# A two-layer decoder kernel on eight cores: loads placed elsewhere in SP's order, two casts moved from VectorE to ScalarE, and the second layer's attention heads grouped by chunk

## The chip, the cores and the metric

The kernel is one program for all eight cores of a Trainium2 chip; each core has one of eight sequences of 100 rows, with all weights for itself. It is written by hand: each engine has its list of instructions, and semaphores order them. The metric is the time of the slowest core in us, the median of several runs.

## The reference, cut

```python
x = ln(x + L0_attn(x)); x = ln(x + L0_xattn(x, ctx)); x = ln(x + L0_ffn(x))      # x: 100 x 256 on each core
x = ln(x + L1_attn(x)); x = ln(x + L1_xattn(x, ctx)); x = ln(x + L1_ffn(x))
# L0_attn: h = ln(x)*w + b; q, k, v = h @ qkv_w.T + qkv_b; softmax over channels; @ proj_w.T + proj_b + x
# L0_xattn: 16 heads of 16 with rotary q and k, each row sees the 65 rows of ctx up to its own
def L0_ffn(x):                       # 8 experts of 352, top 2; a shared expert of 704
    scores = softmax(x @ gate_w.T); w = scores * in_top2
    out = sum_e w[:, e] * (silu(x @ gate_e.T) * (x @ up_e.T)) @ down_e.T
    return out + sigmoid(x @ sgate.T) * (silu(x @ sg.T) * (x @ su.T)) @ sd.T
def L1_attn(x):                      # 8 heads of 64, keys and values from a latent of 64
    q = x @ Wq.T; lat = x @ Wkv_down.T; k = lat @ Wk_up.T; v = lat @ Wv_up.T
    return softmax(q @ k.T / 8) @ v @ Wo.T
# L1_xattn: gelu(x @ ctx.T) @ ctx;  L1_ffn: sigmoid(xr @ W_r) * (relu(xk @ W_k)**2 @ W_v)
```

## The kernel before

The six blocks follow each other; within a block rows or channels lie on the partitions and each product is one short group of matmuls into one of eight PSUM banks. `ln` of block n gives X[n + 1]: VectorE takes statistics (bn_stats, bn_aggr), ScalarE makes 1/deviation by a logarithm and an exponential, VectorE scales. `to_channels` turns a block's input (TensorE transposes), ScalarE and VectorE copy the halves to SBUF.

**The expert block** is the long one. Its ten units (eight experts, the shared one in two) each have gate/up weights "gu" (128 x 1408) and down weights "dn" (128 x 768). A product in full precision is made of three in fp32r, so each loaded weight `u_raw` is split: `u_hi` is a cast, `u_lo` the difference. `ACT_HI`, `DVE_LO` and `POOL_LO` say who splits what, and when; before the change VectorE casts gu 3 and dn 0 ahead of the norm's statistics (L940, called at the end of the first layer's cross attention). A unit u on TensorE: `gate_up(u)` (12 products), `hidden_to_channels(u - 1)` (3 transposes, L555), `down(u - 2)` (9 products). ScalarE has silu(u), the copy hidT_hi of unit u - 1 and the casts of `ACT_HI[u]`, in that order; VectorE has hid(u), hidT_lo and its own `DVE_LO[u]`. There are six slots for weights. SP issues twelve loads (`FIRST_LOADS`), and eight (`RELOADED`) each when its slot is free: gu u waits until up(u - 6) is done (semaphore up_ps), dn u until down(u - 6) (down_done).

**Weights of the second layer** lie where early weights of the first were, so their loads wait for v0_ps, k1_ps and k1_ready. Before, wkd, wq, wku and wvu are issued behind the load of gu 9, and wo with all loads of the last two blocks behind dn 8, so ahead of dn 9.

**Second attention.** y3 is less its mean when it is turned, and scaled by 1/deviation later (`turned_scale` brings 1/deviation to the channels, `scale`). Four chunks of 128 channels hold two heads each. Group j has the heads in half j of each chunk, so its scores S2[j] need all four chunks of q2T and k2T; both groups have four exponentials each on ScalarE with the maximum as bias.

`keep_warm` issues bf16 products of zeros whose result nobody reads.

Of the kernel before, what the change touches and what calls it, by code (L numbers as in the profile page):

```python
# [18 lines left out]
ALU = mybir.AluOpType  # L19
# [4 lines left out]
SK = 361  # L24
# [49 lines left out]
L1_AFTER, L1_OUT_AFTER = ("gu", 9), ("dn", 8)  # L74
# [22 lines left out]
def build(nc, I_, out):  # L97
    ctx = ExitStack()
    with ctx:
# [55 lines left out]
        mean3_neg = sb("mean3_neg", [P, 1])  # L155
        first_row = sb("first_row", [P, S])
# [62 lines left out]
        B = [ctx.enter_context(nc.psum_tensor(f"bank{i}", [P, 512], F32)) for i in range(8)]  # L219
# [28 lines left out]
        s2_ps, s2_exp, e2T_ps, e2T_act, e2T_dve = sems("s2_ps s2_exp e2T_ps e2T_act e2T_dve")  # L248
# [28 lines left out]
        def down_of(part, slot):  # L277
# [8 lines left out]
                "scores2": B[5]}  # L286
# [3 lines left out]
        LAT, Q2, K2, V2, S2, E2T = B[3], (B[4], B[0]), (B[5], B[1]), B[6], (B[0], B[3]), (B[1], B[2])  # L290
# [3 lines left out]
        NORM_OF = [X[0][0:S], Y1[0:S, 0:D], y2[0:S], y3[0:S], Y4[0:S, 0:D], Y5[0:S, 0:D], last[0:S]]  # L294
# [5 lines left out]
        def _(sp):  # L300
# [26 lines left out]
            for part, u in FIRST_LOADS:  # L327
                load_part(part, u)
            for part, u in RELOADED:

# [5 lines left out]
                if (part, u) == L1_AFTER:  # L336
                    sp.wait_ge(v0_ps, KC)
                    sp.wait_ge(k1_ps, KC)
                    sp.wait_ge(k1_ready, KC)
                    load(wkd[:], "wkd", ld_l1)  # L340
                    load(wq[:], "wq", ld_l1)
                    load(wku[:], "wku", ld_l1)
                    load(wvu[:], "wvu", ld_l1)
                if (part, u) == L1_OUT_AFTER:
                    load(wo[:], "wo", ld_wo)
                    sp.dma_start(cT[:, :, S:SK], I_["cT"][:, :, S:SK]).then_inc(ld_f, 16)
                    whole = FC - 1
# [888 lines left out]
```

## Time and profile before

| | |
|---|---|
| median of 3 runs | 106.36 us (105.26 to 107.17) |
| profiled execution | 106.1 us, span of its slowest core 104.3 us |
| spans of the cores 0 to 7 | 99.7, 103.4, 104.3, 101.8, 103.4, 103.4, 101.0, 101.8 us |
| busy in the span (core 2) | TensorE 87%, weight loads 71%, VectorE 57%, ScalarE 57%, POOL 39% |
| DMA | 16.74 MB, mean 161 GB/s |

All times in the rows are from the span's start of one execution. The profile cuts the span into 40 slices of 2.6 us. PE is TensorE, PEld its weight loads, DVE VectorE, ACT ScalarE, POOL GpSimd, SPq and ACTq the queues' issue. A row's end in square brackets is the idle time of the engine before it and what ended it.

### The profile page before, as it was taken

The page shows a single profiled execution, that of the slowest core. Times are in us where ns is not written, and L with a number is a line of the kernel's source. Part 1 is how long each engine was busy: PE and PEld are TensorE (multiplying, and loading weights), DVE is VectorE, ACT ScalarE, POOL GpSimd, SP SyncE. Part 2 cuts the span into 40 slices and gives each one's busy share as a digit, 9 for nine tenths or more (in the row PEclk, how much of TensorE's full clock was granted, in tenths as well). Part 3 has the DMA queues.
Part 4 walks back from the last instruction along what each step waited for, and adds up shares of the span by engine and source line. Part 5 has one row for each costly group of instructions (what it writes and reads, how often), then busy time and mean ns, then how long its engine had stood idle before and what let it go on. Part 6 is the DMA issues. An engine that isn't in the chain of part 4 may idle for free.

```text
span 104.3 us, 1610 instructions; the slowest of 8 cores (99.7 to 104.3 us)
## 1 busy us (share of the span) xinstructions
PE 90.6 (87%) x573; PEld 74.0 (71%) x573; DVE 59.1 (57%) x130; ACT 59.8 (57%) x131; POOL 41.1 (39%) x43
## 2 busy tenths in 40 slices
PE   6889999999983999999999999749799999995910
PEld 2266977859932999999999999639398476671800
DVE  5411534486498647598779998061232741646551
ACT  3311766979523795997988651264422721678660
POOL 2100099999998989664999000000000000000000
PEclk9999999999997559999999999995899999999999
DMA  2989999999997108879999996000000000000001
GB/s 64 169 261 308 279 280 317 311 345 327 315 307 248 48 0 272 255 203 349 268 251 252 358 315 243 29 0 0 0 0 6 0 0 0 0 0 0 0 0 39
DMA packets 7166, 16.74 MB, mean 161 GB/s; under 512 B 1248, under 2 KB 3061, under 8 KB 7160
## 3 DMA queue, kind: packets, MB, share of 16 engines
q1 hardware_dynamic: 6872, 16.32, 50.7%
q10 hardware_dynamic: 288, 0.34, 1.7%
q8 instruction: 4, 0.07, 0.2%
q14 instruction: 2, 0.02, 0.0%
HBM read 16.55 MB, written 0.10 MB: 160 GB/s over the span
## 4 chain that ended last, share of the span: by engine, by line
PE 71%; DVE 13%; issue 5%; DMA 4%; ACT 3%; SPq 1%; DVEq 0%
PE bank L366 49%; DMA row_qk<-in_bias_qk 4%; DVE u_hi L940 3%; PE bank L479 3%; PE bank L555 2%; PE bank L484 2%; DVE stats L913 2%; PE bank L379 2%; PE bank L382 2%; PE bank L641 2%; PE bank L657 1%; PE bank L667 1%; PE bank L376 1%; ACT e L810 1%; DVE x L922 1%
## 5 line engine op out<-in xcount | busy, mean ns | idle before, releaser
L724 POOL TENSOR_TENSOR u_lo<-u_raw,u_hi 128x704 fp32r<-128x704 f32 (+1 forms) x17 | 31.3, 1864 | 4.2 <-ACT u_hi L744 3.6
L744 ACT ACTIVATE u_hi<-u_raw 128x768 fp32r<-128x768 f32 (+1 forms) x17 | 17.9, 1091 | 5.3 <-DMA u_raw<-in_units 5.3
L1013 DVE TENSOR_TENSOR u_lo<-u_raw,u_hi 128x768 fp32r<-128x768 f32 (+1 forms) x11 | 15.2, 1397 | 0.0
L366 PE MATMUL bank<-u_hi,x2T_hi 128*100 128x352 f32 x40 | 14.2, 356 | 0.0
L366 PE MATMUL bank<-u_hi,x2T_lo 128*100 128x352 f32 x40 | 14.0, 349 | 0.0
L366 PE MATMUL bank<-u_lo,x2T_hi 128*100 128x352 f32 x40 | 13.9, 349 | 0.0
L402 PE MATMUL bank<-warm 128*128 128x512 bf16 x33 | 10.9, 450 | 0.9 <-POOL epsb L684 0.9
L1070 DVE SCALAR_TENSOR_TENSOR hid<-bank,wtm,sg 100x352 f32<-100x352 f32 x10 | 5.8, 579 | 8.2 <-issue 5.0
L366 PE MATMUL bank<-u_hi,hidT_hi 128*100 128x256 f32 x30 | 9.7, 322 | 0.0
L366 PE MATMUL bank<-u_hi,hidT_lo 128*100 128x256 f32 x30 | 9.1, 304 | 0.0
L366 PE MATMUL bank<-u_lo,hidT_hi 128*100 128x256 f32 x30 | 9.0, 301 | 0.0
L366 PEld LDWEIGHTS bank<-u_hi,x2T_hi 128*100 128x100 f32 x40 | 7.4, 185 | 0.1
L366 PEld LDWEIGHTS bank<-u_lo,x2T_hi 128*100 128x100 f32 x40 | 7.4, 184 | 0.1
L366 PEld LDWEIGHTS bank<-u_hi,x2T_lo 128*100 128x100 f32 x40 | 7.3, 182 | 0.1
L402 PEld LDWEIGHTS bank<-warm 128*128 128x128 bf16 x33 | 3.5, 115 | 5.0 <-issue 2.3
L855 ACT ACTIVATE hidT_hi<-bank 128x300 fp32r<-128x300 f32 x10 | 4.2, 420 | 3.8 <-PE bank L555 3.7
L849 ACT ACTIVATE sg<-bank,rstd 100x352 f32<-100x352 f32 x10 | 5.5, 548 | 1.4 <-PE bank L366 1.4
L555 PE MATMUL bank<-consts,hid 100*128 100x100 f32 x30 | 4.3, 250 | 2.2 <-DVE hid L1070 2.2
L737 ACT ACTIVATE lnv<-mv,epsb 100x1 f32<-100x1 f32 x7 | 2.1, 294 | 7.2 <-DVE mv L918 7.2
L810 ACT ACTIVATE e<-bank,maxs 100x100 f32<-100x100 f32 x20 | 5.0, 355 | 1.6 <-DVE maxs L989 1.6
L366 PEld LDWEIGHTS bank<-u_hi,hidT_lo 128*100 128x100 f32 x30 | 5.5, 183 | 0.0
L366 PEld LDWEIGHTS bank<-u_hi,hidT_hi 128*100 128x100 f32 x30 | 5.4, 181 | 0.1
(209 smaller groups left out, 179.3 us busy)
## 6 DMA issues: line engine op xcount, KB each, us to landing
u_raw<-in_units SPq DMA_DIRECT2D x10, 704.0 KB, 8.8
u_raw<-in_units SPq DMA_DIRECT2D x10, 384.0 KB, 13.6
wq<-in_wq SPq DMA_DIRECT2D x1, 512.0 KB, 7.3
wo<-in_wo SPq DMA_DIRECT2D x1, 512.0 KB, 11.3
cT<-in_cT SPq DMA_DIRECT2D x1, 261.0 KB, 8.6
qkv_w<-in_qk_w ACTq DMA_DIRECT2D x1, 256.0 KB, 4.5
qkv_w<-in_qk_w SPq DMA_DIRECT2D x1, 256.0 KB, 5.2
qkv_w<-in_v_w SPq DMA_DIRECT2D x1, 256.0 KB, 5.4
```

Of the source, the lines that this page charges most:

```text
L366: done = mm(dst, a, b, start=start and n == 0, stop=stop and n == len(pairs) - 1)
L402: mm(IDLE[stage][:], warm[:].broadcast_to([P, P]), warm[:].broadcast_to([P, 512]), start=True, stop=True)
L479: mm(bank, q1r[:, c], k1blk[:, u], start=False, stop=True).then_inc(s1_ps, 1)
L555: t = T(HIDT[u % 2][:, c * S:(c + 1) * S], hid[0:S, u % 2, chunk(c)], ident[0:S, 0:S])
L724: G.tensor_tensor(u_lo[slot][:, piece], u_raw[slot][:, piece], u_hi[slot][:, piece].bitcast(F32), ALU.subtract).then_inc(u_split[part, u % ...
L744: A(u_hi[u % SLOTS][:, cols], u_raw[u % SLOTS][:, cols], ACT.Copy).then_inc(u_split[part, u % SLOTS], 1)
L810: a = A(e[0:S, u, h], bank[0:S, h * S:(h + 1) * S], ACT.Exp, bias=maxs[0:S, row, h:h + 1])
L849: A(sg[0:S, u % 2], GATE[u % 2][0:S, 0:I], ACT.Silu, scale=rstd[0:S, 2:3]).then_inc(silu_ready, 1)
L855: A(hidT[0][:, u % 2], group(HIDT[u % 2][:, 0:IC * S]), ACT.Copy).then_inc(hidT_hi, 1)
L940: V.tensor_copy(u_hi[u % SLOTS][:, cols], u_raw[u % SLOTS][:, cols]).then_inc(u_split[part, u % SLOTS], 1)
L1013: V.tensor_tensor(u_lo[slot][:, cols], u_raw[slot][:, cols], u_hi[slot][:, cols].bitcast(F32), ALU.subtract).then_inc(u_split[part, u % SL ...
L1070: V.scalar_tensor_tensor(out=hid[0:S, u % 2, 0:I], in0=UP[u % 2][0:S, 0:I], scalar=wtm[0:S, w:w + 1], in1=sg[0:S, u % 2], op0=ALU.mult, op ...
```

## The change

- **Start**: the row of q/k biases is loaded ahead of SP's half of the q/k weights; TensorE adds the bias rows ahead of the transposes of x, with 5 + 1 idle products in place of 9.
- **Loads**: wkd, wq, wku, wvu and wo come between `FIRST_LOADS` and `RELOADED`; the loads of the last two blocks come behind all of `RELOADED`.
- **Casts**: dn 0 is cast on ScalarE after the first half of gu 2, gu 3 on ScalarE behind the table load for silu. VectorE casts nothing more.
- **Norm 3**: ScalarE's copy of y3 / -256 goes to an SBUF tile `shrunk`; the statistics are taken from it as soon as the mean is there, with the logarithm's scale making up for 256 squared; the centred y3 is made from it too. 1/deviation comes before ScalarE's copy of xT, and `turned_scale` before the latent product.
- **Second attention**: q and k are made by pairs of chunks; group g has the four heads of chunks 2g and 2g + 1, the two halves of the rows write to two neighbouring banks, one maximum reads both banks (PSUM is now one tensor of eight banks). Group 0 keeps four exponentials; group 1 is shifted by its maximum on VectorE and has one exponential. Heads, values and rows of wo are indexed to fit.

```diff
@@ sync
             load(X[0][0:S], "x", ld_x)
-            sp.dma_start(qkv_w[:, 1, 0:2 * D], I_["qk_w"][:, 1]).then_inc(ld_q, 16)
             sp.wait_ge(cleared, 1)
             load(row_qk[0:1], "bias_qk", ld_bqk)
+            sp.dma_start(qkv_w[:, 1, 0:2 * D], I_["qk_w"][:, 1]).then_inc(ld_q, 16)
...
             for part, u in FIRST_LOADS:
                 load_part(part, u)
+            sp.wait_ge(v0_ps, KC)
+            sp.wait_ge(k1_ps, KC)
+            sp.wait_ge(k1_ready, KC)
+            load(wkd[:], "wkd", ld_l1)
+            load(wq[:], "wq", ld_l1)
+            load(wku[:], "wku", ld_l1)
+            load(wvu[:], "wvu", ld_l1)
+            load(wo[:], "wo", ld_wo)
             for part, u in RELOADED:
...
                 load_part(part, u)
-                if (part, u) == L1_AFTER:
-                    sp.wait_ge(v0_ps, KC)
-                    sp.wait_ge(k1_ps, KC)
-                    sp.wait_ge(k1_ready, KC)
-                    load(wkd[:], "wkd", ld_l1)
-                    load(wq[:], "wq", ld_l1)
-                    load(wku[:], "wku", ld_l1)
-                    load(wvu[:], "wvu", ld_l1)
-                if (part, u) == L1_OUT_AFTER:
-                    load(wo[:], "wo", ld_wo)
-                    sp.dma_start(cT[:, :, S:SK], I_["cT"][:, :, S:SK]).then_inc(ld_f, 16)
...
+            sp.dma_start(cT[:, :, S:SK], I_["cT"][:, :, S:SK]).then_inc(ld_f, 16)
+            whole = FC - 1
+            sp.dma_start(cN[:, 0:whole], I_["cN"][0:whole * P].rearrange("(f p) d -> p f d", p=P)).then_inc(ld_f, 16)
+            sp.dma_start(cN[0:FROWS[-1], whole], I_["cN"][whole * P:SK]).then_inc(ld_f, 16)
+            load(wr[:], "wr", ld_r)
+            load(wk[:], "wk", ld_r)
+            load(wv[:], "wv", ld_r)
@@ tensor
-            keep_warm(0, 9)
-            pe.wait_ge(ld_c, 16)
-            to_channels(0, X[1])
+            keep_warm(0, 5)
             pe.wait_ge(filled, SET_ONES)
             pe.wait_ge(ld_bqk, 16)
             for i in range(2):
                 row_added(QK0[i][0:S, 0:D], row_qk[:, i * D:(i + 1) * D], True)
+            keep_warm(0, 1)
+            pe.wait_ge(ld_c, 16)
+            to_channels(0, X[1])
...
             to_channels(3, y3, y3_ready, 1)
-            keep_warm(3, 1)
+            turned_scale(3)
...
+            for g in range(G2):
+                for m in (2 * g, 2 * g + 1):
+                    done = product(Q2[g][:, m % 2 * S:(m % 2 + 1) * S], [(wq[:, k, chunk(m)], xT[:, k]) for k in range(KC)])
+                done.then_inc(q2_ps, 1)
+                if g == 0:
+                    pe.wait_ge(lat_ready, 1)
+                for m in (2 * g, 2 * g + 1):
+                    done = product(K2[g][:, m % 2 * S:(m % 2 + 1) * S], [(wku[:, chunk(m)], latT[:])])
+                done.then_inc(k2_ps, 1)
+            for g in range(G2):
+                pe.wait_ge(q2_ready, g + 1)
+                pe.wait_ge(k2_ready, g + 1)
+                for i in range(2):
+                    for half in range(2):
+                        part, c = slice(half * D1, (half + 1) * D1), 2 * g + i
+                        product(banks[0:S, S2[g] + half, i * S:(i + 1) * S], [(q2T[part, c], k2T[part, c])]).then_inc(s2_ps, 1)
@@ scalar
             half_split_hi("gu", 2, 0)
+            split_hi("dn", 0)
             turned_copied(E1T[3], 3, e1T_ps, e1T_act)
...
             nc.scalar.preload_act_table_set("silu_and_others")
+            split_hi("gu", 3)
...
-            A(y3[0:S], ACC[0:S, 0:D], ACT.Copy, scale=-1.0 / D, accum_out=mean3_neg[0:S]).then_inc(mean3_ready, 1)
+            A(shrunk[0:S], ACC[0:S, 0:D], ACT.Copy, scale=-1.0 / D, accum_out=mean3_neg[0:S]).then_inc(mean3_ready, 1)
             act.wait_ge(mean3_ready, 1)
-            A(y3[0:S], ACC[0:S, 0:D], ACT.Identity, bias=mean3_neg[0:S]).then_inc(y3_ready, 1)
+            A(y3[0:S], shrunk[0:S], ACT.Identity, bias=mean3_neg[0:S], scale=-float(D)).then_inc(y3_ready, 1)
+            inverse_deviation(3, D)
             chunk_copied(3, 0)
-            inverse_deviation(3)
...
-            for j in range(G2):
-                exponentials(S2[j], j, G1 + j, s2_exp)
+            act.wait_ge(s_max, G1 + 1)
+            for n in range(QH):
+                a = A(e[0:S, 0, n], banks[0:S, S2[0] + n // 2, n % 2 * S:(n % 2 + 1) * S], ACT.Exp, bias=maxs[0:S, G1, n:n + 1])
+            a.then_inc(s2_exp, 1)
+            act.wait_ge(s2_shifted, 1)
+            A(e[0:S, 1], e[0:S, 1], ACT.Exp).then_inc(s2_exp, 1)
@@ vector
             context_of(1)
-            split_hi("gu", 3)
-            split_hi("dn", 0)
             dve.wait_ge(y2_copied, 1)
...
-            dve.wait_ge(y3_ready, 1)
-            V.bn_stats(stats[0:S, 3], y3[0:S]).then_inc(ln_st, 1)
+            dve.wait_ge(mean3_ready, 1)
+            statistics(3)
             chunk_copied(3, 1)
-            aggregated(3)
...
-            for j in range(G2):
-                less_maximum(S2[j], j, G1 + j, s2_ps)
+            for g in range(G2):
+                dve.wait_ge(s2_ps, QH * (g + 1))
+                V.tensor_reduce(maxs[0:S, G1 + g].rearrange("p (b h) -> p b h", b=2), scores2(g), X_AXIS, ALU.max, negate=True).then_inc(s_max, 1)
+            dve.wait_ge(s_max, G1 + G2)
+            V.tensor_tensor(four_heads(e[0:S, 1]), scores2(1), four_heads(maxs[0:S, G1 + 1].unsqueeze(2).broadcast_to([S, QH, S])),
+                            ALU.add).then_inc(s2_shifted, 1)
```

## Rows read from the trace of the kernel before

**Rows 1.** The page: span, clock by slice, DMA rate by slice, POOL's costliest group.
```profile
span 104.3 us, 1610 instructions; the slowest of 8 cores (99.7 to 104.3 us)
...
PEclk9999999999997559999999999995899999999999
...
GB/s 64 169 261 308 279 280 317 311 345 327 315 307 248 48 0 272 255 203 349 268 251 252 358 315 243 29 0 0 0 0 6 0 0 0 0 0 0 0 0 39
...
L724 POOL TENSOR_TENSOR u_lo<-u_raw,u_hi 128x704 fp32r<-128x704 f32 (+1 forms) x17 | 31.3, 1864 | 4.2 <-ACT u_hi L744 3.6
```

**Rows 2.** The cores: span and mean granted clock of TensorE.
```profile
core 0: 99.7 us, clock 0.986
...
core 2: 104.3 us, clock 0.951
```

**Rows 3.** The chain of waits of core 2: start, length, what.
```profile
29.07 3.65 DVE u_hi L940 x2
...
33.65 6.91 PE bank L366 x26
...
44.29 1.93 PE bank L366 x12
...
65.73 2.88 issue
```

**Rows 4.** Timeline of core 2, 0 to 10 us: start, length, instruction.
```profile
1.60 0.27 SPq L302 DMA_DIRECT2D row_qk<-in_bias_qk  x1
...
5.22 0.42 PE L376 MATMUL bank<-consts,x 100*128 100x100 f32 x2 [0.31 <-DVE x L922]
...
6.06 1.08 PE L382 MATMUL bank<-row_qk,first_row 128*100 128x256 f32 x4 [0.42 <-DMA row_qk<-in_bias_qk]
...
7.41 1.89 PE L366 MATMUL bank<-qkv_w,xT 128*100 128x256 f32 x8
```

**Rows 5.** Timeline of core 2, ScalarE, 14 to 76 us.
```profile
25.37 0.83 ACT L750 ACTIVATE u_hi<-u_raw 128x704 fp32r<-128x704 f32 x1
...
31.27 0.40 ACT L835 ACTIVATE x2T_hi<-bank 128x100 fp32r<-128x100 f32 x2 [0.40 <-PE bank L376]
...
35.10 1.28 ACT L843 ACT_TABLE_LOAD   x1
...
36.84 2.10 ACT L744 ACTIVATE u_hi<-u_raw 128x1408 fp32r<-128x1408 f32 x2
```

**Rows 6.** The same view: a single cast of gate/up weights (gu 7).
```profile
46.83 1.37 ACT L744 ACTIVATE u_hi<-u_raw 128x1408 fp32r<-128x1408 f32 x1
```

**Rows 7.** Windows of core 0: length, busy by engine (PE, PEld, DVE, ACT, POOL), clock, DMA.
```profile
33.60:40.00 6.40, 6.40 (x44) 6.18 (x43) 3.95 (x19) 5.94 (x10) 6.23 (x5) 1.00 0.51 156
...
64.00:74.00 10.00, 7.51 (x57) 6.02 (x56) 3.98 (x11) 5.26 (x12) 0.00 (x0) 1.00 0.00 0
```

**Rows 8.** The same windows of core 2.
```profile
33.60:40.00 6.40, 6.36 (x24) 6.17 (x25) 3.82 (x16) 5.06 (x10) 6.01 (x5) 0.54 0.15 40
...
64.00:74.00 10.00, 7.78 (x48) 7.11 (x47) 3.00 (x5) 3.51 (x6) 0.00 (x0) 0.83 0.07 28
```

**Rows 9.** Timelines of core 2's SP queue, ScalarE and TensorE around unit 9.
```profile
57.40 0.61 SPq L306 DMA_DIRECT2D u_raw<-in_units  x1
...
67.24 0.84 ACT L744 ACTIVATE u_hi<-u_raw 128x768 fp32r<-128x768 f32 x1 [4.06 <-DMA u_raw<-in_units]
...
69.25 0.48 PE L555 MATMUL bank<-consts,hid 100*128 100x100 f32 x3 [2.22 <-DVE hid L1070]
```

**Rows 10.** Timeline of core 2, 73 to 93 us: the second layer's attention.
```profile
77.07 0.25 ACT L874 ACTIVATE scale<-bank 128x100 f32<-128x100 f32 x1 [0.90 <-PE bank L395]
...
79.51 1.09 PE L366 MATMUL bank<-k2T,q2T 64*100 64x100 f32 x13
...
80.49 1.05 DVE L989 TENSOR_REDUCE maxs<-bank 100x4 f32<-100x400 f32 x2 [1.72 <-PE bank L366]
...
81.10 1.99 ACT L810 ACTIVATE e<-bank,maxs 100x100 f32<-100x100 f32 x8 [1.29 <-DVE maxs L989]
```

More of the change, by code:

```diff
@@ L155, in build @@
         mean3_neg = sb("mean3_neg", [P, 1])
+        shrunk = unused_copy
         first_row = sb("first_row", [P, S])
@@ L218, in build @@
         om = sb("om", [P, 2, KC])
-        B = [ctx.enter_context(nc.psum_tensor(f"bank{i}", [P, 512], F32)) for i in range(8)]
+        banks = ctx.enter_context(nc.psum_tensor("banks", [P, 8, 512], F32))
+        B = [banks[:, i] for i in range(8)]
         ld_x, ld_c, ld_bqk, ld_rows, ld_q, ld_v, ld_k, ld_b, ld_pw, ld_rope, ld_xv, ld_xq, ld_mask = sems(
@@ L293, in build @@
         KK, R, Y6 = (B[1], B[2]), B[3], B[4]
-        NORM_OF = [X[0][0:S], Y1[0:S, 0:D], y2[0:S], y3[0:S], Y4[0:S, 0:D], Y5[0:S, 0:D], last[0:S]]
+        NORM_OF = [X[0][0:S], Y1[0:S, 0:D], y2[0:S], shrunk[0:S], Y4[0:S, 0:D], Y5[0:S, 0:D], last[0:S]]
         block = ctx.enter_context(nc.Block())
@@ L614, in _ @@
             residual(Y4[0:S, 0:D], X[4][0:S])
[L615 removed]
+            keep_warm("turned2", 2)
             transposes(E2T[1], 1, s2_exp, e2T_ps)
@@ L621, in values2 @@
                 pe.wait_ge(e2T_act if j else e2T_dve, 1)
-                for c in range(QC):
-                    done = product(C2[j][0:S, c * w:(c + 1) * w], [(eT[0:S, j, c], v2a[0:S, 2 * c + j])])
+                for n in range(QH):
+                    head = 2 * (2 * j + n % 2) + n // 2
+                    done = product(C2[j][0:S, n * w:(n + 1) * w], [(eT[0:S, j, n], v2a[0:S, head])])
                 done.then_inc(c2_ps, 1)
@@ L639, in _ @@
                 for i in range(2):
-                    c = 2 * j + i
-                    done = mm(Y4[0:S, 0:D], a2T[:, c], wo[:, c], start=False, stop=(c == QC - 1))
+                    done = mm(Y4[0:S, 0:D], a2T[:, 2 * j + i], wo[:, 2 * i + j], start=False, stop=(j == G2 - 1 and i == 1))
             done.then_inc(y4_ps, 1)
@@ L935, in norm @@
                 V.tensor_scalar_mul(X[n + 1][0:S], less_mean[0:S], rstd[0:S, n:n + 1]).then_inc(ln_out, 1)
-            def split_hi(part, u):
-                dve.wait_ge(ld_u[part, u % SLOTS], 16 * use(u))
-                cols = COLUMNS[part]
-                V.tensor_copy(u_hi[u % SLOTS][:, cols], u_raw[u % SLOTS][:, cols]).then_inc(u_split[part, u % SLOTS], 1)
             def chunk_copied(n, k):
@@ L1101, in _, with scores2, four_heads @@
                                        op0=ALU.mult, op1=ALU.mult).then_inc(q2_ready, 1)
-            for j in range(G2):
-                less_maximum(S2[j], j, G1 + j, s2_ps)
+            def scores2(g):
+                return banks[0:S, S2[g]:S2[g] + 2, 0:2 * S].rearrange("p b (h s) -> p b h s", s=S)
+            def four_heads(ap):
+                return ap.rearrange("p (b h) s -> p b h s", b=2)
+            for g in range(G2):
[4 more added lines that the diff above has]
+                            ALU.add).then_inc(s2_shifted, 1)
             dve.wait_ge(filled, SET_V2)
```

38 lines of the change are left out of this document (7 added, 31 removed).

## The prediction

> **What bounds the kernel now.** I read the page first: the span is 104.3 us and TensorE's granted clock has two dips, in slices 13 to 15 and 28 to 29, the first together with a pause of the DMA (48 and 0 GB/s in slices 14 and 15), the second after the DMA's end [rows 1]. The cores differ by 4.6 us, and the order of the spans follows their mean clock: core 0 at 0.986 takes 99.7, core 2 at 0.951 takes 104.3 [rows 2]. The metric is the slowest core, so I work on core 2 and use core 0 as the same program without dips. The windows confirm that use: between 33.6 and 40.0 us core 2 was granted 0.54 on average (so mostly 1.2 GHz) and core 0 1.00 (2.4 GHz); between 64 and 74 us 0.83 and 1.00 [rows 7, 8].
>
> The chain of waits then says what precedes each dip [rows 3]. The first: 3.65 us in two casts on VectorE, after which the statistics of the second norm, then the low halves x2T_lo, and only then TensorE's router products; they begin at 33.65, and TensorE had been fed thinly since 30 us. The second: 2.88 us in which nothing on the chain runs, then hid of unit 9. Its cause is seen on ScalarE: the cast of the down weights of unit 9 waited 4.06 us for the load, and that load was issued only at 57.40, behind the seven loads that SP issues after the load of unit 8's down weights; silu(9) stands behind this cast in ScalarE's order, and TensorE idled 2.22 us [rows 9]. In between TensorE sets the pace: the twelve gate/up products of a unit take 1.93 us at full clock [rows 3]. The rest (start, second layer's attention, two last blocks) is one chain of short dependent steps.
>
> **The change part by part**, on core 2's span.
>
> (a) Start. Before, the 256 KB second half of the q/k weights is issued ahead of the row of q/k biases, which is issued at 1.60 and released TensorE at 6.06; four row products took 1.08, the doubling followed, and the q/k products started at 7.41 [rows 4]. Now the small row is first and the large load some 0.5 to 0.6 us later; the row products stand ahead of the transposes of x. At the 169 to 261 GB/s of slices 2 and 3 [rows 1], 262 kB less in front is 1.0 to 1.5 us, so an estimate of 4.7 to 4.9 for the row's landing; four row products to 5.7, one filler product to 6.0, transposes (before at 5.22, when nothing else held them) at 6.0, xT about 0.9 later as before, q/k products at about 6.95: a gain of 0.45. Bounds: if the row landed before 4.0, the transposes start at 5.2 as before and the products at 6.3, a gain of 1.1; if it came as late as before, the transposes now wait behind it, and the loss is 0.3. The row is nearest to the middle. The load moved back lands at 7.0 at the latest, which the same number covers. Filler products fall from nine to six, so TensorE idles about 1.7 us from 3.0; I leave the clock at full there.
>
> (b) No casts on VectorE. The cast of dn 0 goes to ScalarE after half of gu 2: about 0.84 (the size of dn 9's, [rows 9]); it sits at 26.2 to 27.05, where ScalarE was idle before eT of group 3 behind the half cast of 25.37 [rows 5]. Cost 0 to 0.1. The cast of gu 3 (1.37 us, the size of gu 7's [rows 6]) goes behind the table load for silu. With VectorE free the statistics can begin when y2 is copied, 30.9 instead of 32.64; x2T_lo must still wait for x2T_hi (31.27 plus two copies) and ends at 31.95 instead of 33.6. The router products and unit 0 start 1.6 us earlier. What is late next: ScalarE. Its chain maximum, exponentials, table load (ended 36.38, [rows 5]) also moves 1.65 us, to 34.7, but then the cast takes 1.37, and silu(0) starts at 36.05 instead of 36.39. At full clock TensorE has finished units 0 and 1's gate/up at 36.1 and waits until hid(0) at 37.25: a new idle time of 1.15, then some 0.5 before unit 1's hid because two casts of 2.1 us in sum (at 36.84 in [rows 5]) precede silu(1). Against the old kernel at full clock (units 0 and 1 from 33.9 to 37.8) the gain at this point is only 0.25. Behind the moved cast queue silu(0) and all later casts; POOL waits for it (gu 3's low halves, now 36.0 to 39.4) and is needed for unit 3 at about 41, so this is covered by 1.5 us; if it were not, each us is paid in full. Bounds: a gain of 0.6, if the later ScalarE steps of units 1 and 2 find slack, to a loss of 0.2, if the cast of dn 0 makes eT late.
> The trace has each VectorE cast about as long as a POOL subtraction (1.86 on average, [rows 1]): 3.65 for 2176 columns [rows 3]. The Trainium skill, VectorE: DVE Perf Modes, section on the perf-mode tier table, gives an fp32 copy within SBUF 2x speed, 1227 ns for 2048 elements, by which these two would be about 1.3 us (an estimate from that page). By it the move to ScalarE (2.2 us) would lose time; by the row it wins. The page SBUF — State Buffer, section SBUF: two separate sides, has VectorE's two-port modes and GpSimd hold a shared port pair exclusively, with which the trace agrees.
>
> (c) The first half clock. On core 2 the 24 products of units 0 and 1 and the last two of the router lie on the chain for 6.91 us; two units at full clock take 3.86, the router's two some 0.3, and 0.2 is latency that stays [rows 3]. Without the fall: minus 2.5. The windows say the same from the other side: 6.4 us at 0.54 have lost 2.9 [rows 8]. I take it that it goes: the thin stretch ahead of it shortens from about 3.7 to 2.0 us.
>
> (d) Loads. The five second-layer loads (1.38 MB) are now issued before the reloads. SP waits first for v0_ps, k1_ps and k1_ready, all there by 17 us, and is idle until up_ps of unit 0; so nothing it is moved past is late at issue. In the queue they follow the first twelve loads, whose last lands at about 35, and run into the pause of 48 and 0 GB/s [rows 1]; at 300 GB/s they end at 38.5 to 39, gu 6 (721 kB, issued about 34) at about 41. ScalarE wants it at about 42. Cover 1 us. dn 9 is now issued when unit 3's down part is done, about 50.5, and needed at about 62; with the 9.8 us that it took from issue to use before [rows 9], it is there. So TensorE's wait of 2.22 goes, with 0.1 around it: minus 2.3. cT, cN and the last block's weights follow and are wanted 20 us later.
>
> (e) The second half clock. Ten us at 0.83 have lost 1.7 [rows 8], of which 0.1 may lie in idle time: minus 1.6. Core 0 shows that the fall is no part of the program [rows 7].
>
> (f) Second layer's attention. Statistics of y3 start about 0.5 us earlier, on the shrunk copy, and 1/deviation comes ahead of xT's copy on ScalarE; scale, which ended the wait of latT at 77.07 to 77.32, would be there at 76.3, while xT slips 0.35 later. TensorE is then busy: latent, q, k of both halves, scores from about 79.35 instead of 79.51, but the first four heads are complete after 8 products (0.54) instead of at 80.45. First maximum 80.1 instead of 80.49; exponentials of the first four 80.7; for the second four one shift on VectorE (0.57 each, as the maximum) and one pass of 0.54 on ScalarE replace four, ready 82.4 instead of 83.09 (81.10 and 1.99) [rows 10]. VectorE's copy of v stands behind the shift and the first eT copy behind that, so of 0.7 only 0.4 reaches the first transposes; I take minus 0.5 with what the banks may give. Bounds: 0 to minus 1.0.
> The score products of one half of the rows follow each other every 68 ns (13 in 1.09 with the tail, [rows 10]); now halves alternate and go to different banks. TensorEngine Tiling (Array Packing) in the Trainium skill, section Key Properties, says tiles on different rows run in parallel; by that the eight would take 0.27, and the sum would be 0.27 less. No run so far shows it.
>
> **Sum**: -0.45 -0.25 -2.5 -2.3 -1.6 -0.5 = -7.6, so core 2 at 96.7. Core 0, without (c) and (e): 99.7 - 3.5 = 96.2 [rows 2]. Both ways agree within 0.5. The profiled execution took 106.1 us for a span of 104.3, 1.8 around it: 98.5. The median of the runs, 106.36, is 0.26 above it: 98.8, and as the slowest of eight counts, I round up: **98.9**.
>
> **Rivals.**
> R1: A clock fall stays on some core. For it: core 2 fell twice [rows 8], the first time after a wait of only about 1.3 us in a thin stretch, (b) makes a new idle of 1.15 plus 0.5 at the same place, and the start has 1.7. Against: core 0 had the same gaps and no fall, and part of units 0 and 1 at half clock would hide in ScalarE's wait. Price 1.6 as in (e) to 2.5 as in (c): 100.5 to 101.4. Chance 0.27.
> R2: The loads placed in the pause make gu 6 late. At 200 GB/s from 34.6 the five and gu 6 end at 45, 3 us after ScalarE wants it, plus a fall of 1.5: 103.4. The busy slices show 203 to 358 [rows 1]. Chance 0.06.
> R3: Slower than before: the same mechanism as a collapse. It decides when more than 7.5 us are lost at gu 6, that is below (1.38 + 0.72 MB) over 15.6 us = 134 GB/s in the pause; time 107 and more. No busy slice is near. Chance 0.02.
> R4: The change doesn't do what it says at the tail: dn 9 stays late because the queue has as many bytes as before; (d) and (e) missing, 102.8. Against it are 11 us between issue and need. Chance 0.04.
> R5: More than forecast: (a), (b) and (f) at their better bounds, 1.1, 0.6 and 1.0: 97.4. Chance 0.10.
> The forecast has 0.51.
>
> **Range and chances.** R2, R3 and R4 (0.12) stay out; the forecast, R1 and R5 reach from 97.0 to 101.6. A change of 2% (below 104.2 or above 108.5) is about what this kernel's measurement tells from none. Forecast, R1, R5 and R4 are faster than that, R2 mostly; with something left for errors of the sum 0.95, within 0.03, slower 0.02.
>
> **What would show it.** In the changed profile: q/k products near 6.9; no VectorE cast, the router's low products near 31.7, silu(0) near 35.6 behind a 1.37 cast and a TensorE wait for hid of about 1 us; the slice at 36 to 39 filled with DMA; no ScalarE wait of several us for u_raw; unit 9's transposes straight behind unit 7's down part; clock 1.00 in both windows. Wrong would be: a wait of u_hi for DMA at units 2 or 3, a granted clock of 0.5 after 36, or scores whose maximum does not come before 6 us after y3.

## The result, and the profile after

The changed kernel takes 102.51 us (median of 4 runs, 101.95 to 103.08), the kernel before 106.35 beside it: ratio 0.967, 95% interval 0.957 to 0.978. Faster, as forecast, but 3.6 us short of the 98.9 that was predicted and outside the range (97.0 to 101.6). The profiled execution took 102.21 us, with a span of 100.4 on core 6.

The cores of the changed kernel, span and mean granted clock (against [rows 2]):
```profile
core 0: 98.1 us, clock 0.995
...
core 2: 99.1 us, clock 0.987
...
core 6: 100.4 us, clock 1.000
```
The spread is 2.3 us instead of 4.6, and the slowest core is one that was granted the full clock all the time: the clock no longer orders the cores. The page says the same, with clock and DMA rate by slice (against [rows 1]), and shows what grew, GpSimd's subtractions (mean 1996 ns, before 1864):
```profile
PEclk9999999999999999999999999999999999999999
...
GB/s 41 106 336 290 268 286 319 331 369 324 301 327 318 310 242 289 353 259 273 344 201 7 253 217 257 0 0 0 0 0 7 0 0 0 0 0 0 0 0 41
...
L720 POOL TENSOR_TENSOR u_lo<-u_raw,u_hi 128x704 fp32r<-128x704 f32 (+1 forms) x17 | 33.4, 1996 | 2.7 <-ACT u_hi L740 2.6
```
Both dips are gone, and slices 14 and 15, which had moved 48 and 0 GB/s, now move 310 and 242. The chain of waits of core 6 (against [rows 3]) has no casts on VectorE and no 2.88 us of nothing, but two new pieces, the first at the start and the second in the expert block:
```profile
1.43 3.92 DMA row_qk<-in_bias_qk
5.48 2.00 PE banks L380 x4
...
34.95 1.28 ACT L840
36.24 1.39 ACT u_hi L740
37.70 12.92 POOL u_lo L720 x6
...
66.26 1.06 PE banks L364 x9
```
I cut each core's trace at four points that every version has: first q/k product, copy of y ahead of the second norm (y2), copy of y ahead of the third (y3), statistics of the fourth norm (n4). Core 2 before had 7.41, 30.49, 73.79, 88.37 and the end at 104.3. The forecast's terms put 6.95, 30.03, 66.68, 80.76 and 96.7 there. Core 6 after has 8.88, 32.01, 69.97, 84.50 and 100.4:

| stretch | before, core 2 | forecast | after, core 6 | miss |
|---|---|---|---|---|
| to y2 | 30.49 | 30.03 | 32.01 | +1.98 |
| y2 to y3 | 43.30 | 36.65 | 37.96 | +1.31 |
| y3 to n4 | 14.58 | 14.08 | 14.53 | +0.45 |
| n4 to end | 15.9 | 15.9 | 15.9 | 0 |

The three misses add up to 3.7 us, all of the difference between 100.4 and 96.7. The experiments take them one by one; the names in the next table are theirs.

The same four points, over the eight cores of each version's profile (a range is the lowest to the highest core):

| version | q/k products, mean / latest | y2 to y3 | y3 to n4 | lowest clock at 34 to 40 / 60 to 74 |
|---|---|---|---|---|
| before | 7.27 / 7.63 | 38.97 to 43.30 | 14.58 | 0.54 / 0.88 |
| after | 7.44 / 8.88 | 37.95 to 38.89 | 14.53 | 1.00 / 1.00 |
| start_old | 7.74 / 9.81 | 37.92 to 39.06 | 14.53 | 1.00 / 1.00 |
| load_first | 9.07 / 10.19 | 37.93 to 38.11 | 14.53 | 1.00 / 1.00 |
| rows_behind | 7.04 / 7.55 | 38.01 to 39.04 | 14.53 | 1.00 / 1.00 |
| w9 | 7.53 / 7.81 | 37.92 to 38.35 | 14.53 | 1.00 / 1.00 |
| casts_back | 7.12 / 7.60 | 38.08 to 39.39 | 14.53 | 0.51 / 1.00 |
| b_casts | 7.43 / 8.68 | 37.91 to 39.59 | 14.58 | 1.00 / 1.00 |
| gu3_early | 7.55 / 8.40 | 35.72 to 40.58 | 14.53 | 1.00 / 1.00 |
| loads_mid | 7.45 / 8.79 | 37.92 to 37.97 | 14.53 | 1.00 / 1.00 |
| l_wo | 7.58 / 8.55 | 37.94 to 38.16 | 14.53 | 1.00 / 1.00 |
| early_mid | 7.35 / 7.62 | 35.74 to 35.76 | 14.53 | 1.00 / 1.00 |
| no_fill | 7.40 / 8.83 | 37.95 to 40.85 | 14.16 | 1.00 / 1.00 |
| best | 7.31 / 7.65 | 35.29 to 35.75 | 14.16 | 1.00 / 1.00 |

Chip time alone tells less than this table: executions of one kernel lie 1 us and more apart, while y3 to n4 is the same within 0.02 us on all eight cores. The profiled execution of start_old (104.89 us) was a slow one for its kernel, so its latest start (9.81) may not be typical.

### The profile page after: what moved, and what is told of

It reads as the page before. It is cut to its first block, busy times and chain, and to the rows that moved or that the text cites. A ratio compares the mean times of both kernels' runs of the same rounds, so it can differ in the third digit from the quotient of the medians.

```text
span 100.4 us, 1597 instructions; the slowest of 8 cores (98.1 to 100.4 us)
## 1 busy us (share of the span) xinstructions
PE 86.4 (86%) x565; PEld 70.2 (70%) x569; DVE 57.5 (57%) x129; ACT 61.0 (61%) x130; POOL 43.3 (43%) x43
## 4 chain that ended last, share of the span: by engine, by line
PE 63%; POOL 13%; DVE 8%; ACT 7%; DMA 4%; issue 3%; DVEq 0%; ACTq 0%
PE banks L364 37%; POOL u_lo L720 13%; DMA row_qk<-in_bias_qk 4%; PE banks L380 3%; PE banks L478 3%; DVE stats L915 2%; PE banks L483 2%; PE banks L374 2%; PE banks L637 2%; PE banks L377 2%; PE banks L554 2%; PE banks L653 1%; ACT u_hi L740 1%; ACT L840 1%; PE banks L506 1%
## 5 line engine op out<-in xcount | busy, mean ns | idle before, releaser
L720 POOL TENSOR_TENSOR u_lo<-u_raw,u_hi 128x704 fp32r<-128x704 f32 (+1 forms) x17 | 33.4, 1996 | 2.7 <-ACT u_hi L740 2.6
L364 PE MATMUL banks<-u_hi,x2T_hi 128*100 128x352 f32 x40 | 13.2, 330 | 1.0 <-POOL u_lo L720 1.0
L364 PE MATMUL banks<-u_hi,x2T_lo 128*100 128x352 f32 x40 | 12.9, 323 | 0.0
L364 PE MATMUL banks<-u_lo,x2T_hi 128*100 128x352 f32 x40 | 12.9, 323 | 0.0
L400 PE MATMUL banks<-warm 128*128 128x512 bf16 x25 | 8.4, 440 | 1.2 <-POOL epsb L680 0.9
L364 PE MATMUL banks<-u_hi,hidT_hi 128*100 128x256 f32 x30 | 9.0, 301 | 0.0
L364 PE MATMUL banks<-u_hi,hidT_lo 128*100 128x256 f32 x30 | 8.4, 281 | 0.0
L364 PE MATMUL banks<-u_lo,hidT_hi 128*100 128x256 f32 x30 | 8.4, 279 | 0.0
L364 PEld LDWEIGHTS banks<-u_hi,x2T_hi 128*100 128x100 f32 x40 | 6.6, 165 | 1.2 <-POOL u_lo L720 1.2
L364 PEld LDWEIGHTS banks<-u_lo,x2T_hi 128*100 128x100 f32 x40 | 6.6, 165 | 0.0
L364 PEld LDWEIGHTS banks<-u_hi,x2T_lo 128*100 128x100 f32 x40 | 6.6, 164 | 0.0
```

What stands on the lines that cost most here:

```text
L364: done = mm(dst, a, b, start=start and n == 0, stop=stop and n == len(pairs) - 1)
L400: mm(IDLE[stage][:], warm[:].broadcast_to([P, P]), warm[:].broadcast_to([P, 512]), start=True, stop=True)
L720: G.tensor_tensor(u_lo[slot][:, piece], u_raw[slot][:, piece], u_hi[slot][:, piece].bitcast(F32), ALU.subtract).then_inc(u_split[part, u % ...
```

## Experiments on the start

**start_old**: the changed kernel with the old order of loads and of TensorE.
In words instead of code (minus: changed kernel, plus: this run):
```diff
-load(row_qk); load(qk_w second half)      # SP
+load(qk_w second half); load(row_qk)
-keep_warm(0, 5); row products; keep_warm(0, 1); transposes
+keep_warm(0, 9); transposes; row products
```


> The changed kernel with the start of the kernel before: the second half of the q/k weights ahead of the bias row, nine filler products, transposes, then the row products. Theory (the new start loses, because the four row products after five fillers take 1.8 to 2.0 us instead of 1.08, and the weights' second half lands later): row products 1.1 us again, q/k products start at 6.8 to 7.6 on every core, none at 8.9; the time falls by 0.3 to 0.8 us against 102.5, to about 102.0. Rival 1 (the forecast: the new start gains 0.45): 103.0. Rival 2 (the start is no part of what is missing): 102.5, with everything after 9 us shifted by the same amount on all cores.


Measured: 103.22 us (102.62 to 104.89, ratio 0.969, 0.961 to 0.977). The theory misses: the row products took 1.0 to 2.0 us and the q/k products started at 6.4 to 9.8, since on core 7 the row came only at 7.16. The time is nearest to rival 1's 103.0, but the gain is not steady: the mean start over the 24 cores with the old start (before, start_old, b_casts) is 7.48 us, over the 56 with the new one 7.41.

**w9**: nine fillers instead of five, nothing else.


> The changed kernel with nine instead of five filler products ahead of the row products, the order of loads unchanged. Theory A (the row products are slow because TensorE worked too little before them): the four take about 1.1 us instead of 1.8 to 2.0, and the q/k products start at 7.1 to 7.5, where the second half of the weights comes last; core 6 no longer at 8.9; time 102.0. Theory B (they are slow for another reason, such as the row's own arrival or the order): they still take 1.8 to 2.0, start later by the four fillers on cores whose row lands before 4.9, and the time is 103 or more.


Measured: 102.08 us (101.51 to 102.47; 0.960, 0.952 to 0.967). The row products took 1.03 to 1.91 us, and the q/k products started at 6.6 to 7.8: the latest core is 1.07 us better than in the changed kernel, the mean is not. Theory A holds for the latest core, and only in part for the products: on six cores they still took 1.4 to 1.9 us, 1.67 to 1.91 on the four where they began at 4.7, right behind the nine fillers. The eight q/k products now took 1.94 us on every core, where in the changed kernel they took up to 2.95. There, on core 4, the first of them start about 0.43 us apart and the last 0.21, without a wait between them: on some cores the slow pace of the row products lasted into the q/k products.

**rows_behind** and **load_first** take the two halves of the start apart: the new order of loads with TensorE's old order, and the reverse.


> The changed kernel's order of loads (bias row ahead of the second half of the q/k weights) with TensorE's old order: nine fillers, the transposes of x, then the four row products. Theory (TensorE's order made the loss, since the row products ran on a TensorE that had done only five fillers): transposes at 5.1 to 5.8, row products 1.0 to 1.6 us with no wait for the row on any core, q/k products at 6.9 to 7.5, the eight in 1.9. Rival (the order of loads made it): q/k products wait for the weights' second half on most cores, 7.3 to 7.9.

> The changed kernel's TensorE order (five fillers, row products, one filler, transposes) with the old order of loads (weights' second half ahead of the row). Theory: the row lands at 5.1 to 7.2 as in the two kernels with that order of loads; TensorE idles 2 to 4 us ahead of it, the row products take 2.0 us and the q/k products start at 8.5 to 10, the worst of the four starts; time 103.5 to 104.5. Rival (it is the weights' half that is late in the changed kernel): 7.4, time 102.3.


Measured: rows_behind 102.55 us (2 runs, 101.56 and 103.53), row products 1.03 us on seven cores and 1.69 on one; load_first 104.44 (104.38 and 104.49; 0.988, 0.977 to 0.999), 2.00 us on all eight. Both theories hold in the main, load_first's with a mean start of 9.07 us. So of the start's edits the order of loads is good (mean start 7.04 us, the best of all, against 7.48 of the same TensorE order with the old loads in before, start_old and b_casts, and 7.27 in before alone) and TensorE's new order is bad. With nine fillers but the row products first, w9 has 7.53, so the place of the row products costs something too. All this rests on one execution of each version.

How this is read: TensorE at the start of core 6 of the changed kernel, then of core 6 of the version best, which has nine fillers (start, length, instruction, idle time before and what ended it):
```profile
0.89 2.31 PE L400 MATMUL banks<-warm 128*128 128x512 bf16 x5 [0.89 <-POOL epsb L680]
5.48 2.00 PE L380 MATMUL banks<-row_qk,first_row 128*100 128x256 f32 x4 [2.27 <-DMA row_qk<-in_bias_qk]
...
8.88 1.94 PE L364 MATMUL banks<-qkv_w,xT 128*100 128x256 f32 x8
```
```profile
0.89 4.02 PE L401 MATMUL banks<-warm 128*128 128x512 bf16 x9 [0.89 <-POOL epsb L679]
5.53 1.08 PE L381 MATMUL banks<-row_qk,first_row 128*100 128x256 f32 x4 [0.61 <-DMA row_qk<-in_bias_qk]
...
7.64 1.94 PE L365 MATMUL banks<-qkv_w,xT 128*100 128x256 f32 x8 [0.21 <-DVE xT L952]
```
TensorE was released by the row at the same time in both, 5.5 us. After five fillers and 2.27 us of idling the four products took 2.00 us, after nine and 0.61 they took 1.08, and the q/k products came 1.24 us sooner.

## Experiments on the expert block

**casts_back**: the casts of gu 3 and dn 0 on VectorE again, the rest as changed.


> The changed kernel with the casts of gu 3 and dn 0 back on VectorE, behind the two contexts, as before. Theory (the missing time of the expert block comes from GpSimd's idle 2.6 us and from VectorE's wait for silu behind the cast of gu 3 on ScalarE): no wait of TensorE for hid or u_lo over 0.4 us, GpSimd without an idle of over 1 us ahead of gu 3, router products 1.65 us later, and the distance from the first q/k product to the third norm's y copy about 60 us instead of 61.3 to 62.1; with the clock at 1.00 the time is about 101.2. Rival 1 (the forecast's term: the casts' move gained 0.25): 102.8. Rival 2 (the move was what kept the clock up in the thin stretch ahead of unit 0): a granted clock near 0.5 at 34 to 40 us on some core, 105.


Measured: 103.35 us (102.01 to 103.99). The windows of its core 7 (length, busy by engine, granted clock, DMA), as one of six cores that fell:
```profile
28.00:34.00 6.00, 3.99 (x25) 2.21 (x23) 5.00 (x9) 2.41 (x8) 5.43 (x4) 0.92 0.98 313
34.00:40.00 6.00, 6.00 (x23) 5.80 (x23) 3.69 (x16) 4.75 (x8) 5.62 (x4) 0.51 0.90 240
```
Rival 2's mechanism is what happened, not its time (105): without the move of the casts the first fall comes back, with the DMA pause filled (240 GB/s, where [rows 8] had 40). The fall goes with the thin stretch on TensorE, not with the pause of the queues: from 28 to 34 us TensorE was busy for 4.0 to 4.2 of 6.00 us on the six cores that fell, and for 4.65 and 5.34 on the two that did not. The stretch alone doesn't decide it: cores 0 and 7 of the kernel before had 3.89 and 4.23 there and kept 1.00.

The theory missed. It wanted about 60 us from the first q/k product to y3 and no wait of TensorE for hid; it was 61.7 to 63.6 us, and core 4 waited 2.8 us for hid. On cores 3, 4 and 6 ScalarE waited 1.7 to 4.2 us for the reload of gu 6, the two cores that kept their clock among them.

**b_casts**: the reverse, the kernel before with only the casts moved.


> The kernel before with only the two casts moved to ScalarE (dn 0 behind half of gu 2, gu 3 behind the table load). Theory (the casts' move ends the first clock fall and brings the waits for hid and GpSimd; the order of loads ends the wait for dn 9 and with it the second fall): granted clock 1.00 from 28 to 60 us on all cores, ScalarE waits 3.5 to 4.3 us for dn 9 as before, clock 0.88 between 60 and 74 on several cores, TensorE waits 0.9 for hid and 1.0 for GpSimd's u_lo, y2 to y3 37.95 + 2.2 = 40.2 us or a little less; time 103.5 to 104.5. Rival (the loads in the pause keep the first fall away): clock 0.5 to 0.8 at 34 to 40 as before, 105.5 or more.


Measured: 103.09 us (102.58 to 104.48; 0.972, 0.959 to 0.984). The clock was 1.00 on all cores from 28 to 74 us, the second fall gone too, which neither theory had. ScalarE's wait for dn 9 shrank to at most 3.3 us; y2 to y3 was 37.9 to 38.0 on the four cores where it was at most 1.6, not 40.2. So my sum for this run was wrong: dn 9's load has caught up, from both sides. On core 0 unit 9 begins 1.1 us later than on core 0 of the kernel before (31.86 behind y2 for 30.78), since the casts' move costs the units that much, and SP issues dn 9's load at 52.34 us instead of 54.69. The wait saved by the loads and the delay made by the casts overlap.

**gu3_early**: the cast of gu 3 in two halves ahead of the copy of y, in ScalarE's idle time there.
```diff
-HALVED = ("gu", 2)
+HALVED = (("gu", 2), ("gu", 3))
...
                 if c == 0:
                     half_split_hi("gu", 2, 1)
+                    half_split_hi("gu", 3, 0)
+                else:
+                    half_split_hi("gu", 3, 1)
...
-            split_hi("gu", 3)        # behind the table load
```


> The changed kernel with the cast of gu 3 on ScalarE in two halves ahead of the y copy (one behind the second half of gu 2, one behind the second context's copy), not behind the table load. Theory (as for casts_back): GpSimd starts gu 3's low halves near 34 instead of 35.2 to 37.7, silu(0) about 1.3 us earlier, TensorE's waits for hid (0.9 to 2.2 us in sum) and for u_lo (0.5 to 1.4) gone, y copy at most 0.2 late; time 100.5 to 101.3. Rival (GpSimd is simply too slow beside a busy VectorE, at 2.17 us a piece): only the wait for hid goes, u_lo stays late; 101.8. If neither matters: 102.5.


Measured: 103.36 us (102.4 to 103.48; 0.970, 0.962 to 0.978), no gain, but the stages split by core: y2 to y3 35.7 us on cores 5 and 7, 40.6 on core 0. Neither expectation had that, though the times of single stages (silu(0) 1.3 us earlier, the wait for hid at unit 0 gone) came as the theory said. The cause is on ScalarE, core 0 of this version:
```profile
45.30 2.11 ACT L740 ACTIVATE u_hi<-u_raw 128x1408 fp32r<-128x1408 f32 x2 [4.89 <-DMA u_raw<-in_units]
```
gu 6 landed at 45.3. With a faster start of the block ScalarE ran into the reload that the second-layer loads had been put ahead of, and on cores 0 and 1 (waits of 4.89 and 3.85 us) the granted clock fell to 0.91 over 40 to 60. Over the eight cores the stage follows this wait: y2 to y3 is 35.7 and 35.8 us at waits of 0.6 and 0.9, 36.8 at 1.9, 37.8 and 37.9 at 2.9 and 3.0, 39.6 and 40.6 at 3.9 and 4.9. The other four executions spread alike, by 2.7 to 4.3 us over their cores. The changed kernel has the same wait, smaller, on five cores; core 7, and below it TensorE's waits there between 34 and 68 us (total, times, longest):
```profile
44.58 2.12 ACT L740 ACTIVATE u_hi<-u_raw 128x1408 fp32r<-128x1408 f32 x2 [2.72 <-DMA u_raw<-in_units]
```
```profile
PE banks L554 <- DVE hid L1065: 2.2, 2, 1.3
PE banks L364 <- DVE u_lo L1010: 0.5, 1, 0.5
```
TensorE's waits are put down to VectorE, whose hid and u_lo were late because ScalarE's casts were; nothing in these two lines names the DMA.

**loads_mid**: wkd, wq, wku and wvu behind the reload of gu 9, wo behind dn 9. **l_wo**: only wo.


> The changed kernel with the four first second-layer loads (wkd, wq, wku, wvu) behind the reload of gu 9 instead of ahead of all reloads, and wo behind dn 9; dn 9 stays ahead of the last blocks' loads. Theory (1.38 MB queued ahead make gu 6 late on the cores that start early, GpSimd's low halves set the pace on those that start late): ScalarE's waits of 0.4 to 2.7 us for u_raw at 42 to 45 us are gone, the wait of TensorE for VectorE's u_lo (0.5 to 1.4 on cores 0, 1, 3, 7) shrinks or becomes one for GpSimd's of about 1.0, y2 copy to y3 copy 37.9 to 38.1 us on all cores; time 102.2, within 0.5 of the changed kernel. Rival 1 (only the queue is the bound): y2 to y3 about 36 us, time 100.7. Rival 2 (placing the loads in the pause was what kept the clock up): a granted clock below 0.9 at 34 to 40, 105.

> The changed kernel with wo (524 kB) alone behind dn 9, the other four second-layer loads as changed. Theory of the queue: gu 6 lands 1.3 to 2 us earlier, ScalarE's wait for u_raw 0 to 1 us; where that was the bound y2 to y3 falls from 38.9 to about 38.0, and GpSimd's u_lo ends the other waits; time 102.2. If bytes ahead of gu 6 are not the cause: the waits of 1.9 to 2.7 us stay, 102.5.


Measured: loads_mid 102.4 us (102.33 to 103.12; 0.967, 0.959 to 0.975), y2 to y3 37.92 to 37.97 on all cores, no wait for u_raw on any. l_wo 102.58 (102.11 to 102.82; 0.965, 0.956 to 0.974), the wait left on three cores (0.5, 1.0 and 2.0 us). Both as expected but for the 2.0 (l_wo's theory had at most 1): the bytes ahead in the queue make the wait, and behind it stands a second bound of nearly the same height. It is GpSimd, first in the changed kernel's core 6, then TensorE's waits in loads_mid's core 7:
```profile
33.25 1.83 POOL L720 TENSOR_TENSOR u_lo<-u_raw,u_hi 128x768 fp32r<-128x768 f32 x1
37.70 21.73 POOL L720 TENSOR_TENSOR u_lo<-u_raw,u_hi 128x704 fp32r<-128x704 f32 x10 [2.62 <-ACT u_hi L740]
```
```profile
PE banks L365 <- POOL u_lo L721: 1.0, 1, 1.0
PE banks L555 <- DVE hid L1066: 0.9, 1, 0.9
```
GpSimd stands still for 2.62 us until ScalarE has cast gu 3, and then does ten pieces without a gap at 2.17 us each; the wait of 1.0, which the changed kernel's core 6 has too, comes there at 50.6 us, in front of unit 5.

**early_mid**: gu3_early and loads_mid together.


> Both edits together: the cast of gu 3 in two halves ahead of the y copy, and the second-layer loads behind gu 9. Theory (two bounds close together, the queue and GpSimd's chain; each edit alone runs into the other): no wait of ScalarE for u_raw over 0.5 us, TensorE's waits in the expert block under 0.6 us in sum, y2 copy to y3 copy about 35.5 us instead of 38.0, y2 copy itself 0.7 late; time 100.5 to 101. Rival (the rate of the subtractions under load is the bound): y2 to y3 37 us or more, time 102.


Measured: 99.93 us (99.6 to 100.78; 0.943, 0.934 to 0.952), y2 to y3 35.74 to 35.76 on all eight cores. GpSimd's row of core 6 has all seventeen pieces in one run:
```profile
22.45 33.68 POOL L721 TENSOR_TENSOR u_lo<-u_raw,u_hi 128x704 fp32r<-128x704 f32 x17
```
Each edit alone gave nothing in the median (103.36 and 102.4), both together 2.6 us against the changed kernel: two bounds next to each other. The last ten pieces take 2.22 us on average here and 2.21 in the changed kernel, so the rival (the rate of the subtractions) falls; what counted was the pause in front of them. The time is 0.6 us better than the 100.5 to 101 that I expected, and the stage 0.2 us worse than its 35.5.

The starts of the units on core 6 (first gate/up product, us behind y2) show where the 2.2 us go:

| unit | 0 | 2 | 3 | 4 | 5 | 9 |
|---|---|---|---|---|---|---|
| changed kernel | 1.84 | 7.10 | 10.89 | 14.21 | 18.66 | 31.90 |
| early_mid | 1.84 | 5.96 | 9.64 | 12.96 | 16.22 | 29.68 |

The wait for hid ahead of unit 2 makes 1.1 to 1.3 of them, the wait for GpSimd ahead of unit 5 another 1.2, and 0.2 come back behind.

## Experiments on the attention, and the best version

**no_fill**: without `keep_warm("scores2", 2)` and `keep_warm("turned2", 2)`.


> The changed kernel without the two filler products ahead of the first four heads' transposes and the two ahead of the second's. Theory (TensorE's order behind the scores ate what the early maxima gave: the first transposes start 0.23 us after their exponentials, the second ones 0.62): from the y copy to the statistics of norm 4 14.1 us instead of 14.53, time 102.1. Rival A (VectorE's copy of v, then of eT, is the chain): 14.5, 102.5. Rival B (the fillers held the clock): granted clock below 1.00 behind 74 us, 103 or more.


Measured: 102.88 us (101.79 to 104.27; 0.962, 0.950 to 0.974). The median can't tell; the stage does: y3 to n4 14.16 or 14.17 us on all cores, and the clock was 1.00 on all cores from 74 to 84 us. (Core 4 has a wait of 3.9 us for gu 6 in the profile, with the clock at 0.91, as in gu3_early.)

The changed kernel's core 6 between scores and values (against [rows 10]):
```profile
76.48 0.57 DVE L1105 TENSOR_REDUCE maxs<-banks 100x4 f32<-100x400 f32 x1 [0.64 <-PE banks L364]
76.56 0.60 PE L364 MATMUL banks<-k2T,q2T 64*100 64x100 f32 x8 [0.17 <-ACT k2T L875]
...
77.09 1.05 ACT L878 ACTIVATE e<-banks,maxs 100x100 f32<-100x100 f32 x4 [0.67 <-DVE maxs L1105]
...
78.37 0.51 PE L483 MATMUL banks<-consts,e 100*100 100x100 f32 x4
78.42 0.54 ACT L881 ACTIVATE e<-e 100x400 f32<-100x400 f32 x1 [0.29 <-DVE e L1107]
...
79.15 0.60 PE L400 MATMUL banks<-warm 128*128 128x512 bf16 x2
79.58 0.51 PE L483 MATMUL banks<-consts,e 100*100 100x100 f32 x4
```
The first maximum is 6.51 us behind y3, before 6.70; the second four heads are ready at 78.96, 8.99 behind y3. But their transposes start at 79.58, since two fillers (79.15) stand in TensorE's order. Without fillers:
```profile
75.09 0.60 PE L378 MATMUL banks<-x,consts 100*100 100x256 f32 x2
75.52 0.55 PE L484 MATMUL banks<-consts,e 100*100 100x100 f32 x4
76.12 1.60 PE L365 MATMUL banks<-v2a,eT 100*100 100x65 f32 x16
```
(core 5 of best): second transposes straight behind the residual.

**best**: early_mid, w9 and no_fill in one.


> All edits that helped a stage together: the cast of gu 3 in two halves ahead of the y copy, second-layer loads behind gu 9, nine fillers at the start, no fillers between the scores and the second layer's transposes. Theory (the stages add up, because each of these waits lies on the one chain): q/k products no later than 7.9 on any core and 1.94 us long, y2 to y3 35.75 us, y3 to the statistics of norm 4 14.16 instead of 14.53; against early_mid 0.4 less from the attention and 0 to 0.5 from the start, so 99.2 to 99.6. Rival: without the fillers, or with TensorE's waits gone, a clock fall comes back somewhere: 101 or more.


Measured: 98.63 us (98.47 to 100.21; 0.933, 0.923 to 0.943). It beats the changed kernel by 3.9 us in the medians, and all three stage numbers came as expected (latest q/k products 7.65, y2 to y3 35.3 to 35.75, y3 to n4 14.16); the time is 0.6 us better than the 99.2 to 99.6 expected. The cores lie within 0.7 us:
```profile
core 4: 96.0 us, clock 1.000
core 5: 96.7 us, clock 0.992
```

## Why the prediction was wrong, point by point

**(a) Start, forecast -0.45, wrong.** The sentence that failed is "I leave the clock at full there". The row came at 3.6 to 4.2 us on seven cores, earlier than the 4.8 I took, but behind five fillers the four row products take 2.00 us on six cores, not the 1.08 copied from [rows 4]: TensorE ran at its slow pace there, with a granted clock of 1.00 in the profile. On cores 1 and 3 TensorE then waited 0.8 and 1.4 us for the weights' second half, which I had "covered by the same number". Core 6, whose row came at 5.48, started the q/k products 1.93 us behind the forecast. Over many cores the gain is 0.07 (7.41 against 7.48), and it is gone at y2: the mean there is 30.98 us with the new start and 30.71 with the old one, since on some cores the slow pace lasted into the q/k products. The bound of +0.3 was too near: it took a late row, but not slow products behind it.

**(b) Casts, forecast -0.25 with gu 3's low halves "covered by 1.5 us", wrong.** The router products follow y2 by 1.32 us instead of 3.16, the cast behind the table load takes 1.38 and TensorE waits for hid (0.9 for the 1.15 forecast), all nearly as written. What failed is the cover: I looked at unit 3 and not at the queue behind it. GpSimd lost 2.62 us once and never got it back through ten pieces, and at gu 5 TensorE waited 1.0. Core 0 of the kernel before, whose clock never fell, starts unit 3 at 11.19 us behind y2, unit 5 at 17.76 and unit 9 at 30.78; core 6 of the changed kernel has 10.89, 18.66 and 31.90. So up to unit 3 the gain is 0.30, as forecast, and from unit 5 on it is a loss, 1.12 at unit 9. These 1.4 us between forecast and measurement are the whole miss of the stage y2 to y3 (1.31). The price of the cast's place is 37.95 - 35.74 = 2.2 us (loads_mid against early_mid).
The row of 3.65 us for the two casts, which I took against the Trainium skill's copy rule, holds on seven cores of casts_back and not on the eighth; see the last section.

**(c) First clock fall, forecast -2.5, right**, and casts_back and b_casts show that the casts' move alone ends it. For the size there are rows too: unit 9 starts 33.13 us behind y2 on core 2 before and 33.26 on casts_back's core 7, both after the first fall, and 30.78 on core 0 before, without one: 2.35 and 2.48.

**(d) Loads, forecast -2.3, right in size on the slowest core, wrong in its cover and in being added to (b).** TensorE's wait for dn 9 is gone: unit 9's transposes follow its first product by 3.25 us on core 6, by 5.63 on core 2 before, a gain of 2.38. But the gain was added to (b) as if independent; b_casts, without the loads' move, has 37.9 to 38.0 on four cores, so on those the loads' move gave nothing beyond the casts' move. And gu 6 was late, though not on core 6: I put it at about 41 with 1 us of cover, it landed between 42.6 and 44.6 on the five cores that waited (0.4 to 2.7 us). That is rival R2's mechanism (0.06), in a smaller form than its 3 us.

**(e) Second clock fall, forecast -1.6, right in size.** Before, core 7 had this fall alone and took 40.53 us from y2 to y3, core 0 without any 38.98: 1.55. Either edit seems enough to end it: it is absent in b_casts and in casts_back, in the one profiled execution of each.

**(f) Attention, forecast -0.5, measured -0.05, wrong.** The step that failed is that the earlier exponentials reach the transposes. ScalarE's copy of scale started 2.26 us behind y3 instead of 3.28, more than I took, and bought nothing, since the latent product started 0.28 later (2.15 behind y3 for 1.87) and TensorE was then busy without a gap up to the scores. The first maximum came 0.19 us earlier behind y3, where I had 0.39, the second four heads' exponentials 0.3, and the fillers in TensorE's order took it back; taken out, they return 0.37.
On the score products: the 68 ns of the prediction was a mean over a stretch in which both halves of the rows already ran beside each other. In the trace the single starts before are 88 ns apart while one half is at work. Now each half's products still follow each other every 88 ns, with the other half's in between, so eight start within 0.35 us. The Trainium skill, TensorEngine Tiling (Array Packing), section Key Properties, has different tiles execute in parallel. The trace agrees: two halves start two products in the 88 ns that one took.

R1, which I gave 0.27, did not happen: no core's clock fell from 28 to 74 us. The kernel is slower than even R1's range (100.5 to 101.4), at full clock.

One thing stayed out of the test: best was not run with rows_behind's start, whose mean start is 0.27 us earlier. And why TensorE's pace at the start is slow on some cores and not on others stays open.

## What to carry to other kernels

When work is moved to an engine, ask which queue waits for its result, and follow that queue to its end: a pause in front of an engine that has no slack behind it (GpSimd, 19.5 of 20 us busy from 40 to 60) is paid several units later. Two removed waits must not be added up before it is asked whether the second is still there once the first delay has moved; test such edits in pairs, as each of gu3_early and loads_mid alone showed nothing in the time. Filler work for the clock is part of TensorE's order: where an operand comes earlier, the filler ahead of it has to go.

## What the runs showed of the hardware

The granted clock is not all of TensorE's speed. In the changed kernel's first 3.2 us the filler products of 512 columns start 0.43 us apart, 1.2 columns per ns, as at 1.2 GHz; behind the second layer's scores they start 0.22 us apart, 2.4 columns per ns, as at 2.4 GHz; the granted clock reads 1.00 in both. The four row products took 2.00 us on all eight cores of load_first, which had idled 1.4 to 3.6 us after five fillers, and 1.03 us on seven of rows_behind's, with nine fillers and two transposes in front.

Where a load sits in the queue moves its arrival by more than 1 us: TensorE's first use of the 2 KB bias row was at 3.6 to 5.5 us in the changed kernel, which issues it first (4.0 in the mean), and at 4.65 to 6.8 (5.7 in the mean) in load_first, which issues 256 KB ahead of it.

The two casts on VectorE take about 3.7 us or 1.35, with GpSimd busy beside them both times. casts_back, core 0 and then core 4, two casts each:
```profile
28.01 3.52 DVE L940 CAST u_hi<-u_raw 128x1408 fp32r<-128x1408 f32 x2
```
```profile
30.01 1.35 DVE L940 CAST u_hi<-u_raw 128x1408 fp32r<-128x1408 f32 x2
```
And GpSimd's pieces on core 4 from 28 to 34 us, shortest, median and longest in ns:
```profile
L720 POOL TENSOR_TENSOR u_lo<-u_raw,u_hi x4: 1667/1756/3022, 26.4 to 32.8; 128x704 fp32r<-128x704 f32 x3, 128x768 fp32r<-128x768 f32 x1
```
On core 4 the casts ran through and one GpSimd piece took 3.02 us, its usual 1.67 and the casts' 1.35. On the other seven the casts took 3.5 to 3.7, each ending only after the GpSimd piece under way when it began, and the one piece that ran into the first cast took 2.20. The two do not share the time, one of them waits. The Trainium skill, VectorE: DVE Perf Modes, section on the perf-mode tier table, gives 1227 ns for an fp32 copy of 2048 elements, an estimate of 1.30 us for these 2176, and core 4 agrees with its 1.35. The Trainium skill, SBUF — State Buffer, section SBUF: two separate sides, has the two engines hold the port pair exclusively, with which both rows agree. The prediction sets rule and row against each other; they are the same cast, without and with its wait for GpSimd.
